# A four-layer graph network on one core: the source and target scores of the attention layer computed another way, and the building of the edge-count matrix reordered in runs of blocks

**Profiler page.** How to read it: one execution, slowest core, us unless ns; L and a number is a source line. 1 busy time by engine, 2 the same in 40 slices (tenths; PEclk the granted TensorE clock), 3 DMA queues, 4 the chain that set the end, 5 groups by cost and what they waited for, 6 DMA issues and landing times.

```text
span 951.8 us, 16830 instructions
## 1 busy us (share of the span) xinstructions
PE 836.5 (88%) x6557; PEld 535.9 (56%) x6557; DVE 670.4 (70%) x1166; ACT 441.2 (46%) x846; POOL 32.8 (3%) x26
## 2 busy tenths in 40 slices
PE   4468989999999999989997999997979989989834
PEld 1355657777777777645445444446845545445524
DVE  4999889878988988365006301236379989989976
ACT  5365666777777777523003100112264445455453
POOL 2300000000000000000000000000010030020000
PEclk9989999999999999999998999997589999999957
DMA  3310101121131000032423242000011112112002
GB/s 115 92 49 19 49 31 37 34 75 47 42 105 36 36 19 36 35 139 70 138 87 140 70 144 99 8 0 1 1 31 50 50 51 59 52 50 58 10 1 67
DMA packets 34907, 53.15 MB, mean 56 GB/s; under 512 B 6151, under 2 KB 23335, under 8 KB 34702
## 3 DMA queue, kind: packets, MB, share of 16 engines
q1 hardware_dynamic: 33869, 49.51, 16.3%
q0 software_dynamic: 832, 2.56, 0.9%
q10 hardware_dynamic: 128, 0.00, 0.0%
HBM read 40.20 MB, written 11.85 MB: 55 GB/s over the span
## 4 chain that ended last, share of the span: by engine, by line
PE 55%; DVE 21%; issue 15%; ACT 6%; POOL 1%; DVEq 1%; DMA 1%; ACTq 0%; POOLq 0%
PE acc L712 14%; PE acc L795 13%; PE acc L680 8%; PE acc L810 6%; PE acc L782 4%; PE acc L811 3%; DVE arena L1630 3%; DVE arena L1389 3%; ACT arena L1104 2%; DVE yT L1637 2%; DVE arena L1395 2%; DVE arena L1396 2%; PE acc L673 1%; DVE arena L1387 1%; PE acc L868 1%
## 5 line engine op out<-in xcount | busy, mean ns | idle before, releaser
L912 PE MATMUL acc<-arena 128*128 128x500 f32 (+3 forms) x350 | 160.9, 578 | 12.4 <-DVE arena L1630 10.1
L810 PE MATMUL acc<-arena 128*128 128x100 f16 x1568 | 149.7, 213 | 25.2 <-DVE arena L1396 25.2
L810 PEld LDWEIGHTS acc<-arena 128*128 128x128 f16 x1568 | 131.6, 102 | 43.9 <-DVE arena L1396 29.6
L795 PE MATMUL acc<-arena 128*128 128x500 f32 (+3 forms) x350 | 155.4, 566 | 0.2 <-ACT arena L1036 0.2
L811 PE MATMUL acc<-arena 128*128 128x50 f16 x1568 | 145.2, 192 | 0.0
L811 PEld LDWEIGHTS acc<-arena 128*128 128x128 f16 x1568 | 127.4, 99 | 15.4 <-issue 14.1
L1104 ACT ACTIVATE arena<-aggT,col 128x1000 f32<-128x1000 f32 (+3 forms) x75 | 93.9, 1257 | 87.2 <-DVE arena L1630 87.2
L712 PE MATMUL acc<-arena 125*128 125x512 fp8e4 (+1 forms) x700 | 133.6, 353 | 0.0
L1389 DVE TENSOR_TENSOR arena<-arena 128x4096 f16<-128x4096 f16 x49 | 111.9, 2285 | 0.0
L1036 ACT COPY arena<-acc 128x500 f32<-128x500 f32 (+3 forms) x175 | 93.4, 554 | 37.7 <-PE acc L782 37.7
L1630 DVE SCALAR_TENSOR_TENSOR arena<-arena,col,acc 128x750 f32<-128x750 f32 (+3 forms) x100 | 101.8, 1018 | 11.3 <-ACT arena L1104 8.6
(11 more groups left out here) (252 smaller groups left out, 970.7 us busy)
## 6 DMA issues: line engine op xcount, KB each, us to landing
arena<-counts SPq DMA_DIRECT2D x12, 1600.0 KB, 6.7
counts<-arena SPq DMA_DIRECT2D x25, 400.0 KB, 2.6
arena<-counts SPq DMA_DIRECT2D x50, 128.0 KB, 2.1
arena<-counts SPq DMA_DIRECT2D x25, 144.0 KB, 2.1
x<-in_x SPq DMA_DIRECT2D x5, 312.5 KB
normT<-inverse_degrees SPq DMA_DIRECT2D x1, 1562.5 KB, 6.4
out_x<-x SPq DMA_DIRECT2D x3, 448.0 KB
arena<-counts SPq DMA_DIRECT2D x2, 400.0 KB, 3.0
```

Source lines behind the costliest of these rows:

```text
L795: last = nc.tensor.matmul(acc[:, product_bank(p, k), 0:cw], xd[0:depth(b), b, :], wblk[k % 2][i][0:depth(b), 0:cw], start=(i == 0), stop=( ...
L810: nc.tensor.matmul(to, lo[:, pr, :, c], key[:, pr, 0:2 * KW, c], start=True, stop=False)
L912: last = nc.tensor.matmul(acc[:, starts[k] // per + a, 0:per * P], xN[0:m, b, :], e3[ph % 2][0:m, c:c + per * P], start=isinstance(b, int) ...
```

**Timings so far.**

- time, median of 3 runs: 956.3 us (951.76 to 956.44)
- profiled execution: 953.66 us, span 951.8 us
- PE busy: 836.5 us (88%)
- VectorE (DVE) busy: 670.4 us (70%)
- ScalarE (ACT) busy: 441.2 us (46%)
- GpSimd (POOL) busy: 32.8 us (3%)
- chain that ended last: PE 55%, DVE 21%, issue 15%, ACT 6%

**Reference program.**

```python
edge_index = jnp.stack([src, dst])                       # E = 100000, sorted by dst
x = LN(x + segment_sum((x @ W0)[dst] * w[:, None], src) + b0)              # layer 0
x = LN(x + relu(x @ WS.T + bS + mean_agg(x[src] -> dst) @ WN.T + bN))      # layer 1
h = relu(mean_agg(x[src] -> dst) @ WL + x @ WR + bL)                       # layer 2
x = LN(x + relu(h @ WM1 + bM1) @ WM2 + bM2)
h = x @ W + bias                                                           # layer 3
s_src, s_dst = h @ a[:F], h @ a[F:]
e = leaky_relu(s_src[src] + s_dst[dst], 0.2)
e = exp(e - max(e))
hp = segment_sum(e[:, None] * h[dst], src) / (segment_sum(e, src) + 1e-8) + x
x = LN(x + elu(LN(hp) * gamma + beta))
```

**Patch.** Start-up: the partition index comes from an iota on GpSimd and no longer over DRAM; the thresholds are searched in two parts (tiles 0 to 3, then the rest); ScalarE runs one Sign on a small column ahead; the counts' starts, the first batch and the first one-hots are interleaved; only windows 0 to 2 are gathered ahead of the last count, the others into a ring of 8.

Building: the 25 blocks are joined in runs of 1, 2, 3, 3, 3, 3, 3, 3, 2 and 2 and no longer in pairs, so that one accumulation in a bank takes up to three products; `batch` is cut into four pieces, one per unit from the second batch on; the turning of the input, the degrees and the flags come at the loop's end; the features are loaded late, since their buffer serves as a strip.

Layer 3: target scores are VectorE's products with a row of weights and a sum along the free axis; source scores are turned out of the row by TensorE; four of the seven groups of the row are multiplied between the two parts of the turning forward; the targets' rows come ahead, evicted by both engines; the exponential of the row is made in two parts, the first for the first sweep's columns; the clearing of `smax` moves from VectorE to GpSimd.

```diff
-        PAIRS = NB // 2
...
-        def units_of(p):
-            return range(4 * p, min(UNITS, 4 * p + 4))
...
+        RUNS = [1, 2, 3, 3, 3, 3, 3, 3, 2, 2]
+        BLOCKS_OF = [list(range(sum(RUNS[:g]), sum(RUNS[:g + 1]))) for g in range(len(RUNS))]
+        LAST_RUN = len(RUNS) - 1
+        def units_of(g):
+            return range(UB * BLOCKS_OF[g][0], min(UNITS, UB * (BLOCKS_OF[g][-1] + 1)))
...
-        def pair_steps(p):
+        def run_steps(g):
             steps = []
             for k in range(NQ):
-                steps += [("turn", 2 * p + i, k) for i in range(m)]
+                steps += [("turn", b, k) for b in BLOCKS_OF[g]]
                 if k:
-                    steps.append(("product", p, k - 1))
-            return steps + [("product", p, NQ - 1)]
+                    steps.append(("product", g, k - 1))
+            return steps + [("product", g, NQ - 1)]
...
+        PIECES = 4
+        BATCH_AT = {0: (1, (0, 1)), 1: (1, (2, 3))}
+        for n in range(2, len(BATCHES)):
+            for piece in range(PIECES):
+                BATCH_AT[UT * BATCHES[n][0] - UT // 2 - PIECES + piece] = (n, (piece,))
...
+            act.wait_ge(sign_table, 1)
+            nc.scalar.activation(small[:, 63:64], eps[:], ACT.Sign)
...
-            batch(0)
+            for t0, t1 in ((0, 1), (1, 2), (2, 4)):
+                starts(t0, t1)
+            batch(0)
+            starts(4, 7)
             plain_hots(0)
             weighted_hots(0)
             check(0)
+            for t0, t1 in ((7, 10), (10, NT)):
+                starts(t0, t1)
             for u in range(UNITS):
...
-                n = u // 2 + 1
-                if u % 2 == 0 and n < len(BATCHES):
-                    batch(n)
+                if u in BATCH_AT:
+                    batch(*BATCH_AT[u])
...
+            flags()
...
-            to_features("fwd3", x)
-            def node_terms(q, c0, cw):
-                pe.wait_ge(*emptied("fwd3", min(q + 1, NQ - 1)))
-                for j, b in enumerate(BLOCKS[q]):
-                    nc.tensor.matmul(acc[0:P, q, 2 * j:2 * j + 2], xT[:, b * P:(b + 1) * P], V3[:],
-                                     start=True, stop=True)
-                for j, b in enumerate(DBLOCKS[q]):
-                    m = depth(b)
-                    last = nc.tensor.matmul(acc[0:m, q, 16 + j:17 + j], xT[:, b * DB:b * DB + m], V3[:, 1:2],
-                                            start=True, stop=True)
-                return last
-            pe.wait_ge(w3_in, 3)
-            fill("s3", node_terms)
-            linear("arow", [(A3S[:], xT)])
+            to_features("fwd3", x, PARTS[0])
+            pe.wait_ge(w3_in, 3)
+            linear("arow", [(A3S[:], xT)], PARTS[0], "fwd3")
+            to_features("fwd3", x, PARTS[1])
...
-            fill("hnode", target_rows)
+            fill("hnode", target_rows, PARTS[0], "arow")
+            fill("hnode", target_rows, PARTS[1], "fwd3")
+            linear("arow", [(A3S[:], xT)], PARTS[1], "hnode")
+            def source_terms(q, c0, cw):
+                pe.wait_ge(*emptied("arow", q))
+                for j, b in enumerate(BLOCKS[q]):
+                    last = nc.tensor.transpose(acc[0:P, q, j * P:(j + 1) * P], arow[0:P, b * P:(b + 1) * P], ident[0:P, 0:P])
+                return last
+            fill("s3", source_terms, PARTS[0], "hnode")
+            fill("s3", source_terms, PARTS[1], "arow")
...
+            for b0, b1, seen in ((0, 4 * QB, 3), (4 * QB, 6 * QB, 5), (6 * QB, NB, 6)):
+                m = depth(b1 - 1)
+                dve.wait_ge(*emptied("hnode", seen))
+                terms = sums3[0:m, 0:(b1 - b0) * D].rearrange("p (j d) -> p j d", d=D)
+                link(nc.vector.scalar_tensor_tensor(out=terms, in0=xN[0:m, b0:b1, :], scalar=-1.0,
+                                                    in1=vrow3[0:m].unsqueeze(1).broadcast_to([m, b1 - b0, D]), op0=ALU.add, op1=ALU.mult))
+                link(nc.vector.tensor_reduce(sdb[0:m, b0:b1], terms, AX_X, ALU.add))
...
-                nc.scalar.activation(urow, arow, ACT.Exp, scale=1.0 - ALPHA, bias=small[:, 24:25]).then_inc(exps_ready, 1)
+                nc.scalar.activation(urow[:, first_columns], arow[:, first_columns], ACT.Exp, scale=1.0 - ALPHA, bias=small[:, 24:25]
+                                     ).then_inc(exps_ready, 1)
```

More of the change, by code:

```diff
@@ L55, in gnn_stack @@
     UNITS = -(-NG // UC)
-    SLABS = 4
-    SC = UC // SLABS
+    SC = 8
+    SLABS = UC // SC
+    UB = DB // (GD * UC)
+    UT = TG // UC
     KW = H * GD
@@ L353, in gnn_stack @@
                     FILLED += [(name, q)] * (q < NQ) + [(TURNED[name], q - LAG)] * (q >= LAG)
+            elif name == "fwd3":
+                FILLED += [(name, q) for q in range(NA)] + [("arow", q) for q in range(NA)] + [(name, q) for q in range(NA, NQ)]
+            elif name == "arow":
+                FILLED += [(name, q) for q in range(NA, NQ)]
             elif name not in TURNED.values():
@@ L360, in gnn_stack @@
                     for n in (name, after):
+                        if n == "fwd3" and half[0]:
+                            EMPTIED[id(ev_act)] += [("arow", q) for q in range(NA)]
                         EMPTIED[id(ev_act)] += [(n, q) for q in half if ROUNDS[NUMBER[n]][1][q] is ev_act]
+            elif name == "arow":
+                EMPTIED[id(ev_act)] += [(name, q) for q in range(NA, NQ)]
             elif name not in FOLLOWED.values():
@@ L430, in gnn_stack @@
         BATCHES = [(0, 1)] + [(t, t + TB) for t in range(1, NT, TB)]
-        for t0, t1 in BATCHES[1:]:
-            for t in range(t0, t1):
-                AFTER[t0 - 1, 2].append(("window", t, 0))
-        for k in range(NQ):
[L435 to L439, removed]
+        PIECES = 4
[3 more added lines that the diff above has]
+                BATCH_AT[UT * BATCHES[n][0] - UT // 2 - PIECES + piece] = (n, (piece,))
+        for u, (n, pieces) in BATCH_AT.items():
+            if PIECES - 1 in pieces:
+                for t in range(*BATCHES[n]):
+                    AFTER[u, SLABS - 1].append(("window", t, 0))
+        for k in range(NQ):
+            AFTER[UNITS - 3 + k // 3, k % 3].append(("xturn", k, 0))
+        DEGREES_AT, FLAGS_AT = UNITS - UT // 2 - 1, UNITS - 1
+        AFTER[DEGREES_AT + 1, 0].append(("flag", 0, 0))
+        assert max(BATCH_AT) < DEGREES_AT
+        for g in range(LAST_RUN):
+            slots = [(u, s) for u in units_of(g + 1) for s in range(SLABS)]
+            steps = run_steps(g)
             for n, step in enumerate(steps):
                 AFTER[slots[n * len(slots) // len(steps)]].append(step)
+        SEARCHED = (0, 4, NT)
+        TURN_AFTER = 8
         SIDE, SIDES = {("window", 0, 0): 0}, 1
@@ L448, in gnn_stack @@
                         SIDES += 1
-        for step in pair_steps(PAIRS):
+        for step in run_steps(LAST_RUN):
             if step[0] != "product":
@@ L453, in gnn_stack @@
         XPARTS = 5
-        PRODUCTS = NQ * (PAIRS + 1)
+        XSTRIP = max(g for g in range(len(RUNS)) if RUNS[g] == 3 and g % 2 == 0)
+        PRODUCTS = NQ * (LAST_RUN + 1)
         def side_bank(step):
@@ L500, in later @@
             def later(b):
[L502 to L507, removed]
+                if b == BLOCKS_OF[XSTRIP + 2][0]:
+                    sp.wait_ge(side_mm, SIDE["turn", BLOCKS_OF[XSTRIP][-1], NQ - 1] + 1)
+                    for p0, p1 in ((0, 112), (112, P)):
+                        sp.dma_start(x[p0:p1, :, :], x_in.rearrange("(h p) d -> p h d", p=P)[p0:p1, :, :]).then_inc(x_loaded, 16)
                 if b > 2 * XPARTS:
@@ L656, in _, with fill @@
         def _(pe):
-            def fill(name, steps, part=range(NQ)):
-                before = ROUNDS[NUMBER[name] - 1][0] if NUMBER[name] else None
+            def fill(name, steps, part=range(NQ), before=None):
+                if before is None and NUMBER[name]:
+                    before = ROUNDS[NUMBER[name] - 1][0]
                 for q in part:
@@ L675, in to_features, with linear @@
                 fill(name, steps, part)
-            def linear(name, terms, part=range(NQ)):
+            def linear(name, terms, part=range(NQ), before=None):
                 def steps(q, c0, cw):
@@ L779, in side @@
                     if k == 0:
-                        pe.wait_ge(slab_out, min(2 * SLABS * (a + 1), UNITS * SLABS))
+                        pe.wait_ge(slab_out, min(UB * SLABS * (a + 1), UNITS * SLABS))
                     for j, h in enumerate(BLOCKS[k]):
-                        last = nc.tensor.transpose(acc[0:m, bank, j * P:(j + 1) * P], strip[a // 2 % 2][a % 2][:, h, 0:m], ident[0:P, 0:P])
+                        last = nc.tensor.transpose(acc[0:m, bank, j * P:(j + 1) * P], strip_of(a)[:, h, 0:m], ident[0:P, 0:P])
                 last.then_inc(side_mm, 1)
+            for t in range(NT):
+                if t in SEARCHED:
+                    n = SEARCHED.index(t)
+                    pe.wait_ge(search_ready, n + 1)
```

(83 more changed lines are left out.)

229 lines of the change are left out of this document (117 added, 112 removed).

**After the run.** The kernel now needs 2.5% less time.

The changed kernel takes 931.0 us (median of 4 runs, 928.9 to 931.9) against 955.1 us for the kernel before: a ratio of 0.975, with a 95% interval of 0.9717 to 0.9782, or 24 us. The two traces can be cut at four points that exist in both: the first weighted one-hot (VectorE's first multiplication of one), layer 0's first product, the start of the third layer norm's second part, and the first multiplication of the first sweep.

| stretch | before | after | difference |
|---|---|---|---|
| start-up, to the first weighted one-hot | 30.51 | 23.54 | -7.0 |
| building loop, to layer 0's first product | 384.67 | 380.25 | -4.4 |
| dense layers 0 to 2, to the third norm's second part | 241.32 | 242.05 | +0.7 |
| layer 3's preparation, to the first sweep | 40.61 | 28.19 | -12.4 |
| sweeps and end | 254.69 | 254.57 | -0.1 |

A forecast was written before the change was run, and what follows sets the result against it. Bounds: ScalarE's edge counts, then gather and first one-hot at start-up; TensorE late in building, waiting for VectorE early; TensorE's tiny products in layer 3. 7 + 6 + 12 = 25 us off 956.3 gave 931 us, range 920 to 943.

The forecast's parts named there:

- Start-up: Before the building loop: the first weighted one-hot, begun at 30.51 us, was to come 7 us sooner.
- Building: Building loop: 21 of 91 VectorE additions dropped, about 13 us, and field work leaving the first units; 6 us net.
- Sign table load: Start-up: ScalarE's table load of 1.28 us was to leave the path, within the 7 us.
- search for the tiles' starts begun in parts: Start-up: the search was to start after 4 tiles of 13, within the 7 us.
- The attention layer: Layer 3's preparation: tiny products replaced by 25 more transposes and VectorE's sums; 12 us won.
- tiny products: Layer 3's preparation: products of two columns and of one on TensorE, one behind the other, 22.7 us together, to go.
- the row's four early groups: Layer 3's preparation: four of the row's seven products move into the layer norm's wait; no size of its own.
- a shorter exponential: Layer 3's preparation: a shorter exponential was to stand ahead of the first sweep; no size of its own.
- VectorE's sums: Layer 3's preparation: sums in place of tiny products were to run beside TensorE; no size of their own.
- The fear that ScalarE would stall TensorE: Building loop: up to three copies ahead of each product stall TensorE 0.8 us in 49 units; 970 us, slower 0.04.

**Why the prediction of 931 us was right, and its parts were not.**

The kernel lost 24 us (955.1 to 931.0), and the main causes are two. The first is VectorE's field work, the batches that prepare the next windows' fields: cut into pieces and spread over the building loop's later units, where TensorE sets the pace, it is worth 16.2 us of the loop (389.1 to 372.9 us, measured with the blocks joined in pairs; the times went from 939.0 to 922.1 us). The second is the new preparation of the attention layer, worth 12.4 us (40.6 to 28.2 us; put alone into the kernel before, it took 12.5 us off that stretch). Two other parts of the change cost time and ate some 13 us of gains. The three terms forecast were 7 us for start-up, 6 for building and 12 for the attention layer's preparation; the traces show 7.0, 4.4 and 12.4. The total held because errors inside the terms cancelled, and that was luck.

Start-up, size right, two of three reasons wrong. The prediction gave a Sign table load of 1.28 us taken off the path and a search for the tiles' starts begun in parts a share in the 7 us. But the first gather came at 12.54 us against 12.45: the count now waits for a partition index that GpSimd makes only at 8.43 us, and the second part of the thresholds stands on VectorE ahead of the first start positions. Nearly the whole gain came from letting the first batch follow its own window: with the first batch put back behind all counts, and the turning of its window with it, the first weighted one-hot went from 23.54 to 30.02 us, against 30.51 in the kernel before. And the 7 us did not all arrive: in that run the lag shrank to 4.3 us by the seventh unit, and the kernel took 934.3 us, about 3 us more than the changed one. The step that failed is adding an earlier start in full to the end.

Building, size right within the spread of its traces, the prices of its two parts wrong. The prediction joined up to three blocks to save 21 additions, 13 us of VectorE, gave the field work that leaves the first units no figure of its own, and took 6 us net for both. Measured, it is the other way about. With the blocks joined in pairs instead of runs of up to three, and all else as changed, the kernel took 922.1 us, 9 us less, and the loop 372.9 instead of 380.3 us: the runs cost 7.4 us. So the field work's -16.2 and the runs' +7.4 make -8.8 us. The loop as a whole changed by -4.4, and the +4.4 between them is left for what moved into the loop or to its end (start positions, turning of the input, flags). This remainder was not run by itself, and three traces with the same loop code had it at 380.3, 380.9 and 383.3 us, so it is known to some 3 us only.

The field work was six batches, about 5 us each with their check, in the first eleven units, where VectorE had no slack (29.2 of 30 us busy) and TensorE waited; five of them now lie later, where VectorE has slack (131.6 of 150 us before). Of the 16.2 us, 10.0 are idle time of TensorE and 6.2 are the same matmuls at a higher granted clock (0.98 against 0.95 over the loop). Whether the later place or the cutting matters was not tried apart, nor were whole batches with runs.

For the runs, the rows fit this reading: a block's turns and products can start only when its whole run is built, so a longer run puts TensorE's work off. It was idle 8.4 of 70 us early on, against 3.4 with pairs. The work put off comes back at the end: the work of a run lies in the units of the next one, so that of the last three-block run falls into four units and that of the two-block run behind it into three. There the last four one-hots (from unit 44 to 48) took 38.5 us against 28.0. That mechanism is argued from these rows; that the runs cost time is shown.

The attention layer, size right, made of other pieces than the prediction had. Its sum was 22.7 us of tiny products gone and 11 us given back; the row's four early groups and a shorter exponential it named as gains without a price, and VectorE's sums were to run beside TensorE. On the path the tiny products stood for 20.9 us, since the groups of the two lines overlap, and TensorE was granted half its clock meanwhile (0.50 from 660 to 685 us).

The sums do not run beside a longer path: they are the path. VectorE is busy without a pause from their start at 659.10 us to the scores' extremes at 668.6, while TensorE is done at 664.0 us and waits.

The early groups are a loss: put behind the targets' rows, with all else as changed, the preparation took 22.3 instead of 28.2 us and the kernel 923.8 us. They filled no idle time of the path. They could start only when the turned features were copied, ran at a granted clock of 0.54 of 2.4 GHz, close to the lower level of 1.2 GHz, after TensorE had waited 4 us for VectorE's copy, and stood 6.6 us in front of the turning that VectorE's sums wait for. Part of that is the clock's timing: in two other traces the same four groups took 5.1 us. The Trainium skill's page "TensorE: Matmul & The Clock Gate", section "What's actually happening", states two clock levels, 1.2 and 2.4 GHz; the trace agrees, four groups taking 6.61 us at 0.54 and all seven 5.41 us at 1.00.

The exponentials are a larger gain than counted: with them as before (none early, the whole row in one, the sweeps in a conditional block of their own) 4.5 us come back on ScalarE's path, 2.56 of it two table loads that the prediction missed, one ahead of the first exponential and one at the start of the sweeps' own block. The Trainium skill's page "ScalarE: Activation LUTs", section "What ACT_TABLE_LOAD costs", gives about 1283 ns for the load and 1380 ns more for a drain; the load agrees (1.28 us), the drain does not show here, since the next activation starts 1.29 us after the load's start.

That leaves 12.4 - 4.5 + 5.9 = 13.8 us for replacing the tiny products, with the sums' 7.6 us on VectorE's path already paid; this is a remainder and was not run alone.

The fear that ScalarE would stall TensorE with three copies ahead of each product, 39 us, did not come true: ScalarE was busy 440.2 us against 441.2, and between 160 and 240 us TensorE waited 3.5 us for VectorE's one-hots and 0.9 us for a copy of ScalarE.

**What to carry to other kernels.**

Work of a side engine belongs in the stretch where another engine sets the pace, and not where it sets the pace itself; here moving and cutting five batches of field work was worth 16.2 us of the loop, while runs that removed 21 additions cost 7.4. Grouping that saves a side engine's work delays the first use of each group, so price the deferral on the pace-setting engine against it. Before slipping work into an engine's wait, look at when its inputs are there and what stands behind it in the same queue: idle time that lies in front of the critical work is not free.

**What was not expected of the hardware.**

The first instruction of GpSimd's own code, an iota that waits for nothing, ran 8.43 us after the start, though GpSimd had filled four constants by 0.4 us; what it did in between the profile does not show. In the kernel before the index had been to DRAM and back by then, and VectorE used it at 7.83 us. And a conditional block of its own cost ScalarE a table load of 1.28 us at its first activation, though the block before it had just run exponentials and the new one needs only a Relu; with both in one block there was none.
